# Cross attention: keys in one plain pass of 128 channels and one of four column tiles, with the first heads' keys laid out by DMAs

**Profiler page.** One profiled execution on the slowest core, in us unless ns is written; L12 is line 12 of the kernel. 1 busy time (PEld: TensorE's weight loads), 2 busy tenths in 40 slices (PEclk: granted clock), 3 DMA queues, 4 the chain that ended last, 5 costly groups with the idle time before them and its releaser, 6 DMA issues.

```text
span 146.1 us, 3213 instructions; the slowest of 8 cores (144.6 to 146.1 us)
## 1 busy us (share of the span) xinstructions
PE 138.3 (95%) x1291; PEld 107.9 (74%) x1291; DVE 94.4 (65%) x177; ACT 88.7 (61%) x178; POOL 52.9 (36%) x61
## 2 busy tenths in 40 slices
PE   7889979999999899999999999999999999999982
PEld 7686657775777577787787787877877888888761
DVE  0025796599786888976785876867777745062652
ACT  3033659980396696876767868849849763740240
POOL 5714793542005061161341530720711610618110
PEclk9999999999999999999999999999999999999999
DMA  4899611066600000000000000000000000000000
GB/s 86 159 269 311 232 35 27 5 168 171 170 0 2 4 0 0 4 2 0 4 0 0 4 0 0 0 4 0 0 4 0 2 4 0 0 4 0 0 2 22
DMA packets 5693, 6.22 MB, mean 43 GB/s; under 512 B 1427, under 2 KB 5086, under 8 KB 5678
## 3 DMA queue, kind: packets, MB, share of 16 engines
q1 hardware_dynamic: 5150, 5.57, 14.2%
q10 hardware_dynamic: 528, 0.44, 1.4%
HBM read 4.55 MB, written 0.08 MB: 32 GB/s over the span
## 4 chain that ended last, share of the span: by engine, by line
PE 77%; DVE 11%; DMA 5%; ACT 3%; issue 2%; SPq 0%; DVEq 0%
PE val_ps L1037 22%; PE val_ps L1038 19%; PE val_ps L1040 18%; DMA cT_raw<-in_ctxT 5%; DVE mx L735 5%; PE sc_ps L1005 4%; PE val_ps L894 3%; PE max_ps L971 3%; DVE p_lo L313 2%; PE sc_ps L894 2%; PE max_ps L914 1%; ACT aug L565 1%; DVE aug L660 1%; DVE k_stack L676 1%; PE val_ps L980 1%
## 5 line engine op out<-in xcount | busy, mean ns | idle before, releaser
L1037 PE MATMUL val_ps<-aug,p_hi 128*128 128x269 f16 (+1 forms) x260 | 71.8, 279 | 0.6 <-DVE p_lo L313 0.5
L1038 PE MATMUL val_ps<-aug,p_hi 128*128 128x269 f16 (+1 forms) x260 | 71.4, 278 | 0.0
L1040 PE MATMUL val_ps<-aug,p_lo 128*128 128x269 f16 x240 | 66.7, 278 | 0.0
L585 ACT ACTIVATE p<-sc_ps 128x1024 f32<-128x1024 f32 (+1 forms) x40 | 34.8, 870 | 15.3 <-PE sc_ps L1005 15.3
L735 DVE TENSOR_REDUCE mx<-max_ps 128x2 f32<-128x1024 f32 (+2 forms) x30 | 33.9, 1131 | 13.6 <-PE max_ps L971 8.7
L587 ACT ACTIVATE p_hi<-sc_ps 128x1024 f16<-128x1024 f32 (+1 forms) x40 | 34.8, 870 | 0.0
L319 POOL COPY aug<-v_parts 128x208 f16<-128x208 f16 (+2 forms) x21 | 11.5, 549 | 60.7 <-PE val_ps L1038 60.7
L1037 PEld LDWEIGHTS val_ps<-aug,p_hi 128*128 128x128 f16 (+1 forms) x260 | 25.3, 97 | 7.9 <-issue 1.0
L1038 PEld LDWEIGHTS val_ps<-aug,p_hi 128*128 128x128 f16 (+1 forms) x260 | 25.5, 98 | 3.8
L1040 PEld LDWEIGHTS val_ps<-aug,p_lo 128*128 128x128 f16 x240 | 23.4, 98 | 4.2
L313 DVE TENSOR_TENSOR p_lo<-p,p_hi 128x1024 f16<-128x1024 f32 x20 | 24.5, 1225 | 2.4 <-ACT p_hi L587 2.1
(11 more groups left out here) (135 smaller groups left out, 138.2 us busy)
## 6 DMA issues: line engine op xcount, KB each, us to landing
c_rows<-in_ctx SPq DMA_DIRECT2D x3, 512.0 KB, 9.8
cT_raw<-in_ctxT SPq DMA_DIRECT2D x4, 208.0 KB, 7.0
k_stack<-k_hi SPq DMA_DIRECT2D x8, 103.8 KB, 2.4
cT_raw<-in_ctxT SPq DMA_DIRECT2D x1, 416.0 KB, 8.5
k_stack<-k_lo SPq DMA_DIRECT2D x4, 103.8 KB, 2.4
image_sb<-in_image SPq DMA_DIRECT2D x1, 400.5 KB, 3.9
cT_raw<-in_ctxT SPq DMA_DIRECT2D x1, 349.0 KB, 8.5
values_sb<-in_values SPq DMA_DIRECT2D x1, 228.0 KB, 9.0
```

Source lines behind the costliest of these rows:

```text
L585: nc.scalar.activation(p_32[0:n, :, s0:s0 + k, :].rearrange("p a s q -> p a (s q)"), src, ACT.Exp, bias=P_SHIFT, scale=S_SCALE)
L1037: nc.tensor.matmul(acc, hi, x_hi, start=(s == 0), stop=False)
L1038: last = nc.tensor.matmul(acc, hi, x_lo, start=False, stop=(s == NT - 1))
L1040: nc.tensor.matmul(acc, p_lo[:, par, a, s, :], x_hi, start=False, stop=False)
```

**Old kernel.**

| | us |
|---|---|
| median time (3 runs) | 147.65 (147.56 to 147.73) |
| the profiled execution's own time | 147.86 |
| its span on the slowest core | 146.1 (cores: 144.6 to 146.1) |
| TensorE busy | 138.3 (95%) |
| VectorE busy | 94.4 (65%) |
| ScalarE busy | 88.7 (61%) |
| GpSimd busy | 52.9 (36%) |
| value matmuls, three groups (L1037, L1038, L1040) | 71.8, 71.4, 66.7 (they overlap) |

**Task.**

```python
B, S, C, H, Dh = 4, 256, 160, 20, 8          # per core: 128 query rows; 1597 text tokens + 4 image tokens, E = 256
q = heads(x @ W_q); k_t = heads(text @ W_k); v_t = heads(text @ W_v)
probs_t = softmax(q k_t^T * Dh**-0.5)
text_out = probs_t v_t
qsem = l2norm(probs_t @ text)                # 256 wide, for each head and row
fused = q k_ip^T * Dh**-0.5 + 0.5 * qsem l2norm(ip)^T
out = (text_out + softmax(fused) * mask @ v_ip) @ W_out + b_out + x
```

**Patch.**

- The key projection takes the first 128 channels with plain weights (`k0`, four chunks of up to 416 tokens), and the last 32 channels in one stage (`last`): four column tiles of 32, one for each chunk of tokens, which write partitions 0-31, 32-63, 64-95 and 96-127 of one PSUM bank.
- The first plane of `k_stack` is filled by DMAs, three for each chunk; the last plane by twelve DMAs. GpSimd fills all five planes with the constant, where it filled four.
- The copying of weight columns for the keys goes.
- The text rows are loaded from an array that the host lays out by partition, with three DMAs that ScalarE issues between its stages, where SyncE issued them (five).
- The four lists have a new order. The high part of the last rows stays on ScalarE.

```diff
         c_rows = sb("c_rows", [P, NT, E], F32)
-        first_sb, wk_first, ip_cols, col_sb = bundle("first_sb", first_in, (NE, QUAD * DH), (NE, IP), (1, 6))
-        keys_sb, wk_rest = bundle("keys_sb", keys_in, (NE, C - QUAD * DH))
+        first_sb, wk_main, ip_cols, col_sb = bundle("first_sb", first_in, (NE, P), (NE, IP), (1, 3))
+        keys_sb, wk_last = bundle("keys_sb", keys_in, (NE, C - P))
...
 
-        PE_ORDER = stages_of("""k0 0, k1 0, norms, k0 1, q 0, q 1, k0 2, m 0 0, m 0 1, k0 3, k1 1, m 0 2, m 0 3, v 0, turn 0, s 0, s 1, k1 2,
-            v 1, k1 3, v 2, s 2, v 3, s 3, v 4""")
-        ACT_ORDER = stages_of("""k0 0, k1 0, k0 1, q 0, q 1, k0 2, k0 3, rows 0, rows 1, k1 1, v 0, s 0, k1 2, s 1, v 1, k1 3, rows 2, v 2, s 2,
-            v 3, s 3, v 4, read 0""")
-        DVE_ORDER = stages_of("""k0 0, k1 0, norms, weights, k0 1, q 0, q 1, k0 2, m 0 0, m 0 1, k0 3, m 0 2, m 0 3, parts 0, k1 1, turned 0, v 0,
-            rows 1, k1 2, lo 0 0, v 1, k1 3, v 2, rows 2, lo 0 2, v 3, v 4, lo 0 3, m 1 0, m 1 1, m 1 2, m 1 3, parts 1, turned 1""")
-        POOL_ORDER = stages_of("""const 1, const 2, power, unit, identity, scale 0, rows 0, const 3, const 4, lo 1, first 0, first 1,
-            values 1""")
+        PE_ORDER = stages_of("""k0 0, norms, k0 1, q 1, q 0, k0 2, m 0 0, k0 3, m 0 1, v 0, m 0 2, v 1, m 0 3, last, turn 0, s 0, v 2, s 1,
+            v 3, s 2, v 4, s 3""")
+        ACT_ORDER = stages_of("""k0 0, k0 1, load 0, q 1, q 0, load 1, k0 2, load 2, k0 3, rows 0, v 0, rows 1, v 1, last, s 0, s 1, v 2, rows 2,
+            v 3, s 2, v 4, s 3, read 0""")
+        DVE_ORDER = stages_of("""norms, k0 0, weights, k0 1, q 1, q 0, k0 2, m 0 0, k0 3, m 0 1, m 0 2, m 0 3, parts 0, turned 0, v 0, last,
+            v 1, rows 1, lo 0 0, v 2, rows 2, v 3, lo 0 2, v 4, lo 0 3, m 1 0, m 1 1, m 1 2, m 1 3, parts 1, turned 1""")
+        POOL_ORDER = stages_of("""const 0, power, const 1, const 2, const 3, const 4, unit, identity, scale 0, rows 0, lo 1,
+            first 0, first 1, values 1""")
 
...
         BANKS.update({("k0", c): sc_ps[1][:, c % 2, :] for c in range(NCH)})
-        BANKS.update({("k1", 0): val_ps[0], ("k1", 1): val_ps[1], ("k1", 2): val_ps[1], ("k1", 3): val_ps[1]})
-        BANKS.update({("v", 0): val_ps[0], ("v", 1): max_ps[:, 1, :], ("v", 2): val_ps[0], ("v", 3): max_ps[:, 0, :],
+        BANKS["last",] = sc_ps[1][:, 1, :]
+        BANKS.update({("v", 0): val_ps[0], ("v", 1): val_ps[1], ("v", 2): val_ps[0], ("v", 3): max_ps[:, 0, :],
                       ("v", 4): max_ps[:, 1, :]})
-        BANK_BEFORE = {("k0", 2): ("k0", 0), ("k0", 3): ("k0", 1), ("v", 0): ("k1", 0), ("q", 1): ("norms",), ("k1", 1): ("q", 1),
-                       ("v", 2): ("v", 0), ("k1", 2): ("k1", 1), ("v", 4): ("v", 1), ("k1", 3): ("k1", 2)}
-        VALUES_AFTER = [("v", 2), ("k1", NCH - 1)]
+        BANK_BEFORE = {("k0", 2): ("k0", 0), ("k0", 3): ("k0", 1), ("last",): ("k0", 3), ("q", 1): ("norms",), ("v", 1): ("q", 1),
+                       ("v", 2): ("v", 0)}
+        VALUES_AFTER = [("v", 2), ("v", 1)]
...
-        K_SIGN, K_LO, K_CONST, Q_SIGN, Q_LO, V_TAIL = (slice(i, i + 1) for i in range(6))
+        Q_SIGN, Q_LO, V_TAIL = (slice(i, i + 1) for i in range(3))
+        K_SHIFT = [(NCH * KC - TK) * (c == NCH - 1) for c in range(NCH)]
...
-            def rows_load(h):
-                s = ROW_SLOTS[h]
-                full = slice(s.start, min(s.stop, NT - 1))
-                sp.dma_start(c_rows[:, full, :], ctx[full.start * P:full.stop * P, :].rearrange("(s p) c -> p s c", p=P)
-                             ).then_inc(rows_in[h], 16)
-
             for i in range(len(C_CUT)):
                 columns_load(i)
             sp.dma_start(values_sb[:], values_in).then_inc(values_landed, 16)
-            for h in range(3):
-                rows_load(h)
-
-            sp.wait_ge(pool_init, 1)
-            for at in (0, 64):
-                sp.dma_start(c_rows[at:at + TAIL, NT - 1, :], ctx[T_TAIL:T, :]).then_inc(rows_in[2], 16)
+
+            def first_rows(c):
+
+                for r, part, done in ((0, k_part[0], pro_act), (2, k_part[0], pro_act), (1, k_part[1], pro_dve)):
+                    sp.wait_ge(done, (DVE_AT if done is pro_dve else ACT_AT)["k0", c])
+                    sp.dma_start(k_stack[r:P:KINDS, 0, K_CUT[c]], part[FIRST_ROWS, K_CUT[c]]).then_inc(chunk_in[c], 16)
+
+            def last_rows(c):
+
+                at = slice(c * ROWS, (c + 1) * ROWS)
+                columns = slice(K_SHIFT[c], K_SHIFT[c] + K_CUT[c].stop - K_CUT[c].start)
+                for r, part in ((0, last_part[0]), (1, last_part[1]), (2, last_part[0])):
+                    sp.dma_start(k_stack[r:P:KINDS, QUADS - 1, K_CUT[c]], part[at, columns]).then_inc(quad_in[QUADS - 1], 16)
+
+            sp.wait_ge(const_rows, 1)
+            for c in range(NCH):
+                first_rows(c)
 
             def stack_rows(stack, quad, r, part):
 
-                own = slice((quad - 1) * QUAD * DH, quad * QUAD * DH)
+                at = quad - 1 if stack is q_stack else quad
+                own = slice(at * QUAD * DH, (at + 1) * QUAD * DH)
                 sp.dma_start(stack[r:P:KINDS, quad, 0:part.shape[1]], part[own, :]).then_inc(quad_in[quad], 16)
 
             sp.wait_ge(pro_act, ACT_AT["q", 1])
...
 
-            sp.wait_ge(pro_act, ACT_AT["k1", NCH - 1])
-            sp.wait_ge(pro_dve, DVE_AT["k1", NCH - 1])
-            for quad in range(1, QUADS):
-                sp.wait_ge(const_rows, quad)
+            for quad in range(1, QUADS - 1):
+                sp.wait_ge(const_rows, quad + 1)
                 for r, part in ((0, k_part[0]), (1, k_part[1]), (2, k_part[0])):
                     stack_rows(k_stack, quad, r, part)
+            sp.wait_ge(const_rows, QUADS)
+            sp.wait_ge(pro_act, ACT_AT["last",])
+            sp.wait_ge(pro_dve, DVE_AT["last",])
+            for c in range(NCH):
+                last_rows(c)
             sp.dma_start(output_sb[:], output_in).then_inc(output_landed, 16)
             sp.dma_start(image_sb[:], image_in).then_inc(image_landed, 16)
             sp.dma_start(bout_sb[:], bout).then_inc(bout_landed, 16)
 
...
                 act.wait_ge(pro_pe, PE_AT["k0", c])
                 cut = K_CUT[c]
-                return nc.scalar.activation(k_stack[:, 0, cut], BANKS["k0", c][:, 0:cut.stop - cut.start], ACT.Identity,
-                                            bias=col_sb[:, K_CONST], scale=col_sb[:, K_SIGN])
-
-            def k1(c):
-                act.wait_ge(pro_pe, PE_AT["k1", c])
-                cut = K_CUT[c]
-                return nc.scalar.activation(k_part[0][:, cut], BANKS["k1", c][:, 0:cut.stop - cut.start], ACT.Copy,
+                return nc.scalar.activation(k_part[0][:, cut], BANKS["k0", c][:, 0:cut.stop - cut.start], ACT.Copy,
                                             scale=K_SCALE)
 
+            def last_keys():
+                act.wait_ge(pro_pe, PE_AT["last",])
+                return nc.scalar.activation(last_part[0][:], BANKS["last",][:, 0:KC], ACT.Copy, scale=K_SCALE)
+
+            def rows_load(h):
+
+                s = ROW_SLOTS[h]
+                act.dma_start(c_rows[:, s, :].rearrange("p s c -> p (s c)"), rows_laid[:, s.start * E:s.stop * E]
+                              ).then_inc(rows_in[h], 16)
...
-                    out=k_stack[:, 0, cut], in0=BANKS["k0", c][:, 0:cut.stop - cut.start], scalar=col_sb[:, K_LO],
-                    in1=k_stack[:, 0, cut], op0=ALU.mult, op1=ALU.add)
-
-            def k1(c):
-                dve.wait_ge(pro_act, ACT_AT["k1", c])
-                cut = K_CUT[c]
-                return lo_of(k_part[1][:, cut], BANKS["k1", c][:, 0:cut.stop - cut.start],
+                return lo_of(k_part[1][:, cut], BANKS["k0", c][:, 0:cut.stop - cut.start],
                              K_SCALE, k_part[0][:, cut])
+
+            def last_keys():
+                dve.wait_ge(pro_act, ACT_AT["last",])
+                return lo_of(last_part[1][:], BANKS["last",][:, 0:KC], K_SCALE, last_part[0][:])
 
             def v(i):
...
 
-            def keys(dst, weights, c):
-
-                start = K_CUT[c].start
+            def k0(c):
+
+                bank_free(("k0", c))
+                pe.wait_ge(first_landed, 16)
+                dst, start = BANKS["k0", c], K_CUT[c].start
                 for i, cut in enumerate(C_CUT):
                     if cut.start < start or cut.stop > K_CUT[c].stop:
                         continue
-                    if weights is wk_stack and i == 1:
+                    if i == 1:
                         unread(2)
                     pe.wait_ge(cT_in[i], 16 if i < len(C_CUT) - 1 else 32)
                     for e in range(NE):
-                        last = nc.tensor.matmul(dst[:, cut.start - start:cut.stop - start], weights[:, e, :],
+                        last = nc.tensor.matmul(dst[:, cut.start - start:cut.stop - start], wk_main[:, e, :],
```

(146 more changed lines are left out.)

**Outcome.** The edit cost 4.9% of the run time.

The changed kernel takes 155.44 us (median of 4 runs, 154.47 to 156.03) against 147.69 us for the kernel before: 1.049 times as long, 95% interval 1.040 to 1.058. It is slower by 7.75 us. In the profiled executions the slowest core's span went from 146.1 to 153.5 us, and all eight cores are longer (149.4 to 153.5 us, before 144.6 to 146.1).

The account below looks back on a forecast made before the run. The steady part is bound by TensorE, so the start of the value matmul stream decides: 1.6 - 1.6 + 0.3 = 0.3 us later, of which 0.1 was taken as no change. Predicted 147.7 us, range 146.1 to 149.3.

Parts of the forecast that it names:

- 2.4 us from issue to landing: First heads' keys before the first scores: they now need DMAs, each taking 2.4 us until its data has landed.
- compete with the row loads: Before the first scores: the new key DMAs share with the row loads, which start later; no size given.
- 4.7 us of key passes: TensorE's early work: four second passes go, one pass of four side-by-side tiles comes, 4.7 us less, only partly on the path.
- ScalarE set the pace behind the first scores: After the first scores: ScalarE is the limiting engine, so copies leaving it save 1.6 us.
- values weights: Before the values passes: GpSimd fills five planes, four of them before these weights are ready, estimated for 16.7 us.
- 1.3 (1.6 less 0.3): After the first scores: 1.6 us saved on ScalarE, less 0.3 us for the second unit of scores behind a values pass.
- the first scores 1.6 us later: Start of scores: about 23.2 us instead of 21.63, as two values passes stand ahead of the last maximum chunk.
- the start of the value matmuls 0.3 us: Start of the value matmul stream: 1.6 - 1.6 + 0.3 = 0.3 us later, of which 0.1 was taken.
- 20.6 + 2.5: First scores: last maximum chunk at 20.6 us, then maximum, turn and shift about 2.5 us, given as about 23.2 us.
- the copies that leave ScalarE: After the first scores: two key copies (0.52 us each) and one values copy (0.62 us) go, 1.6 us in all.
- the column tiles one after another: Before the first scores: fp32 tiles run serially, 4.7 us more, about 3 us staying: 150.7 us; slower had chance 0.40.

**Why the prediction was wrong.**

**The outcome and its main cause.** No change was forecast, 147.7 us within 146.1 to 149.3, and the kernel takes 155.44 us, 7.75 us more. The main cause is that the first heads' keys now pass through twelve small SBUF-to-SBUF DMAs on TensorE's critical path, nine of them while 1.66 MB of row loads is in flight: these nine take 5.6 to 6.5 us in the median instead of 1.8 to 1.9, TensorE stands still for 3.7 us on the profiled core (4.1 to 4.7 us on five others), and the clock falls to 1.2 GHz. With these DMAs left out the kernel took 150.41 us: 5.0 us of the 7.75. With ten matmuls that nobody reads also put into TensorE's second idle time, ahead of the first value matmul, it took 148.43 us: another 2.0 us, the second fall of the clock. The last 0.7 us (1.0035 times before, 1.000 to 1.007) is all that is left for the new order and everything else, and it is hardly outside the noise.

**The step that failed: "2.4 us from issue to landing".** The prediction gave the new key DMAs this landing time, which is that of the copies that fill the other planes. In the kernel before these run at 28 us and later, when all loads are through. It did say that the new DMAs compete with the row loads, and then gave that a price of nothing; the sum held no term for it. The keys come in four chunks of tokens, and the low parts of each (what fp16 leaves over) are issued last. Their measured landing is 6.5 us for the first three chunks, and 1.9 us for the fourth, which was issued when the row loads were at their end. Two runs tell why. With the row loads issued later, the DMAs of the first three chunks landed in 1.8 to 2.1 us in the median, and those of the fourth, which then met the loads, in 7.1 and 7.4 us. With the two groups on each other's queue the first three chunks still took 5.8 and 6.3 us. It is the company of the row loads, not the queue. How the DMA engines divide themselves between the two was not measured, nor whether the rows in their old layout would slow the small DMAs as much.

**What was left out: the clock.** No term stood for the half clock after an idle time. The trace shows it twice. After 3.67 us of idle time the next key projection took 3.12 us and not 1.65, and after 2.96 us the first groups of value matmuls ran with the clock at 0.50 of full speed. With unread matmuls in all of TensorE's long waits, and the DMAs kept, the three shorter of six executions took 152.5 to 152.8 us against 155.44; in the longer ones (155.3 to 155.6 us) a single core held up the rest. The Trainium skill, "TensorE: Matmul & The Clock Gate", section "What's actually happening", says that the array's clock has two levels and goes by how busy TensorE was just before; these traces agree.

**Where the saved work went.** TensorE did lose 4.7 us of key passes, as forecast (the tiles took 1.60 us against 1.57 for one plain pass). But the first value matmul waits for a chain of ScalarE, VectorE and GpSimd, not for TensorE. The saved passes behind the first scores turned into 2.96 us of idle time at 34 us, and the clock then fell; filling that idle time was worth 2.0 us. That idle time was there to be forecast: the prediction had ScalarE set the pace behind the first scores, so TensorE had to run dry.

**What held.** The values weights were forecast for 16.7 us and were ready at 16.2. Between the first scores and the first value matmul 1.19 us was given back; the forecast was 1.3 (1.6 less 0.3). The path there was only in part the one forecast: behind ScalarE's exponentials GpSimd's low part (33.08 us, for 2.13 us) stood directly ahead of the copies that TensorE waited for, so the close figure is in part luck. The order of the work was forecast to move the first scores 1.6 us later and the start of the value matmuls 0.3 us. With no DMA to wait for, the medians over the eight cores moved by 1.5 us (20.8 to 22.3) and 0.3 us (31.0 to 31.3). So the sum holds for the kernel without its new DMAs. Small slips in it don't matter: 20.6 + 2.5 is 23.1, not 23.2, and the copies that leave ScalarE add up to 1.7, not 1.6. The prediction also named a way to the slower side, the column tiles one after another; it did not come (1.60 us for all four).

**What to carry to other kernels.**

Read a DMA's landing time from rows in which the same other transfers are in flight, not from a quiet stretch: here the same 26 KB took 1.9 us in quiet and 5.6 to 7.4 us beside row loads. Before a consumer that runs its list in order is made to wait on such a DMA, see that the bulk loads have landed or start well behind it; issuing them a few microseconds later only moved the wait to a later chunk. And work taken off TensorE where another engine sets the pace is only idle time, which can cost the clock; unread matmuls in that gap were worth 2.0 us.

**What was not expected of the hardware.**

One core of the changed kernel, in the profiled execution, lost time in yet another way. The list of instructions of core 7:

```profile
8.37 5.76 POOL L523 MEMSET k_stack<- 128x1662 f16 x4
8.53 5.74 DVE L288 COPY wq_stack<-query_sb 80x128 f32<-80x128 f32 x2 [0.64 <-DMA query_sb<-in_query]
...
14.33 0.92 PE L904 MATMUL sc_ps<-query_sb,wq_stack 80*128 80x128 f32 x4 [3.22 <-DVE wq_stack L288]
```

VectorE's copy of the query weights takes 0.35 us for both halves on the other seven cores. Here it began 0.16 us after GpSimd began to fill four planes and lasted 5.74 us, to the end of the fill; TensorE waited 3.22 us for it. The same happened with unread matmuls put into TensorE's waits, on core 5 of the profiled execution (5.67 us), the core that set its 155.27 us. The Trainium skill, "SBUF — State Buffer", section "Who interferes with whom", says that VectorE's fast copy modes and GpSimd take one shared port pair for a whole instruction, and that whoever comes second is blocked fully. The trace agrees, with more than the rest of one instruction: the copy stayed blocked over four fills in a row. On the other cores the copy ran in the 1.02 us of GpSimd's small operation just ahead of the fills, so less than a microsecond in the order of the two decides over more than 5 us of VectorE's time and over 3 us of TensorE's. The order before had no four fills in a row here, and no core of its profile shows a blocked copy.
